# Causal attention: the score matmuls and the side work share one ring of seven PSUM banks, and a diagonal tile's maximum is one masked instruction

## What was changed

Banks 0 to 5 and 7 become one ring, used in TensorE's program order by by-query tiles, by-key tiles and side work alike; each user waits for the taking of the one seven places before it. The semaphore for side results is split in two, one for those taken by ScalarE and one for those taken by VectorE, and the waits for particular side results are written out. The maximum of a diagonal by-query tile, a plain reduction over its full columns and a masked one over its last 128 before, becomes one masked instruction over all its columns, with a wider mask; `part_max` has two parts in place of three.

```diff
     @staticmethod
+    def taker(r, i):
+        return "act" if CausalPlan.sides(r)[i] in ("q0", "q1", "v0", "v1") else "dve"
+    @staticmethod
+    def sides_taken(engine, r, i):
+        return sum(CausalPlan.taker(s, j) == engine for s in CausalPlan.ROUNDS if s <= r
+                   for j in CausalPlan.sides(s) if s < r or j < i)
+    @staticmethod
+    def bank_users():
+        users = []
+        for r in CausalPlan.ROUNDS:
+            for i in range(CausalPlan.SETS):
+                for h in range(4):
+                    if 0 <= r + 1 < CausalPlan.GROUPS:
+                        users.append(("seen", r + 1, i, h))
+                    if 0 <= r < CausalPlan.GROUPS:
+                        users.append(("keyed", r, i, h))
+                if i in CausalPlan.sides(r):
+                    users.append(("side", r, i, 0))
+        return users
...
-        mask, out_w = sb("mask", [P, P]), sb("out_w", [P, 4, P])
+        mask, out_w = sb("mask", [P, CH]), sb("out_w", [P, 4, P])
-        part_max, unused = sb("part_max", [P, 2, 4, 4, 3]), sb("unused", [P, 3, P])
+        part_max, unused = sb("part_max", [P, 2, 4, 4, 2]), sb("unused", [P, 8, CH])
...
-        side = bank(7)
         out_bank = bank(6)
+        RING = (0, 1, 2, 3, 4, 5, 7)
+        users = plan.bank_users()
+        nth = {user: n for n, user in enumerate(users)}
+
+        def ring_bank(*user):
+            return bank(RING[nth[user] % len(RING)])
...
+        def side_taken(r, i):
+
+            engine = plan.taker(r, i)
+            return side_left[engine], plan.sides_taken(engine, r, i) + 1
...
+            def ring_free(*user):
+
+                if nth[user] >= len(RING):
+                    kind, g, i, h = users[nth[user] - len(RING)]
+                    if kind == "seen":
+                        pe.wait_ge(seen_left, seen_unit(g, i, h) + 1)
+                    elif kind == "keyed":
+                        pe.wait_ge(exped, keyed_unit(g, i, h) + 1)
+                    else:
+                        pe.wait_ge(*side_taken(g, i))
+
             def by_query(g, i, h):
 
-                unit = seen_unit(g, i, h)
-                if unit >= 3:
-                    pe.wait_ge(seen_left, unit - 2)
+                ring_free("seen", g, i, h)
                 t, c = plan.BY_QUERY[i]
                 n, _ = plan.width(False, i)
-                pe.matmul(bank(unit % 3)[:, 0:n], queries[rows(h), g % 3, t * P:(t + 1) * P], keys[rows(h), g % 3, c * CH:c * CH + n],
+                pe.matmul(ring_bank("seen", g, i, h)[:, 0:n], queries[rows(h), g % 3, t * P:(t + 1) * P], keys[rows(h), g % 3, c * CH:c * CH + n],
                           start=True, stop=True).then_inc(seen, 1)
 
             def by_key(g, i, n):
 
-                unit, h = keyed_unit(g, i, n), (n + 2) % 4
-                if unit >= 3:
-                    pe.wait_ge(exped, unit - 2)
+                h = (n + 2) % 4
+                ring_free("keyed", g, i, n)
                 c, kt = plan.BY_KEY[i]
                 m, _ = plan.width(True, i)
-                pe.matmul(bank(3 + unit % 3)[:, 0:m], keys[rows(h), g % 3, kt * P:(kt + 1) * P], shifted[rows(h), g % 2, (c + 1) * CH - m:(c + 1) * CH],
+                pe.matmul(ring_bank("keyed", g, i, n)[:, 0:m], keys[rows(h), g % 3, kt * P:(kt + 1) * P], shifted[rows(h), g % 2, (c + 1) * CH - m:(c + 1) * CH],
                           start=True, stop=True).then_inc(keyed, 1)
 
             def weigh(g, i):
...
 
             def side_work(r, i):
                 work = plan.sides(r)[i]
-                if plan.side_count(r, i):
-                    pe.wait_ge(side_left, plan.side_count(r, i))
+                side = ring_bank("side", r, i, 0)
+                ring_free("side", r, i, 0)
                 if work in ("turn_late", "turn_early"):
                     g, half = (r, 1) if work == "turn_late" else (r + 1, 0)
                     pe.wait_ge(max_ready, 2 * g + half + 1)
...
                         mm = pe.transpose(side[:, t * P:(t + 1) * P], wide_inverse[:, c, t, :], consts["ident"])
                 else:
                     b, c = (r - 4) // 4, int(work[3])
+                    pe.wait_ge(*side_taken(r, 7))
                     for k in range(4):
                         mm = pe.matmul(side, out_w[:, k, :], normed[:, k, c * CH:(c + 1) * CH], start=(k == 0), stop=(k == 3))
                 mm.then_inc(side_made, 1)
 
             for r in plan.ROUNDS:
                 for i in range(SETS):
-                    if 0 <= r + 1 < G and i in (0, 4):
-
-                        pe.wait_ge(side_left, plan.side_count(r - 1, 5))
+                    if 0 <= r + 1 < G and i == 0:
+
+                        pe.wait_ge(*side_taken(r - 1, 2))
+                        pe.wait_ge(*side_taken(r - 1, 4))
                     if 0 <= r < G and i == 0:
-                        pe.wait_ge(side_left, plan.side_count(r - 1, 5) + 1)
+                        pe.wait_ge(*side_taken(r - 1, 5))
                     if 0 <= r < G and i == 4:
-                        pe.wait_ge(side_left, plan.side_count(r, 0) + 1)
+                        pe.wait_ge(*side_taken(r, 0))
+                        if r % 4 == 0:
+                            pe.wait_ge(*side_taken(r - 1, 9))
                     for h in range(4):
                         if 0 <= r + 1 < G:
                             by_query(r + 1, i, h)
...
-                act.activation(probs[:, at % PLACES, h, 0:m], bank(3 + unit % 3)[:, 0:m], ACT.Exp).then_inc(exped, 1)
+                act.activation(probs[:, at % PLACES, h, 0:m], ring_bank("keyed", g, i, n)[:, 0:m], ACT.Exp).then_inc(exped, 1)
...
-                scores = bank(unit % 3)
+                scores = ring_bank("seen", g, i, h)
                 mine = part_max[:, t // 4, t % 4, h, :]
                 dve.wait_ge(seen, unit + 1)
-                plain = n - P if diagonal else n
-                if plain:
-                    ins = dve.tensor_reduce(mine[:, c:c + 1], scores[:, 0:plain], AX.X, ALU.max)
-                    ins.then_inc(seen_left if not diagonal else part_maxed, 1)
                 if diagonal:
-                    dve.tensor_tensor_reduce(unused[:, unit % 3, :], scores[:, n - P:n], mask[:], 1.0, NEG, ALU.add, ALU.max,
-                                             accum_out=mine[:, 2:3]).then_inc(seen_left, 1)
+                    dve.tensor_tensor_reduce(unused[:, unit % 8, 0:n], scores[:, 0:n], mask[:, CH - n:CH], 1.0, NEG, ALU.add, ALU.max,
+                                             accum_out=mine[:, c:c + 1]).then_inc(seen_left, 1)
+                else:
+                    dve.tensor_reduce(mine[:, c:c + 1], scores[:, 0:n], AX.X, ALU.max).then_inc(seen_left, 1)
...
-        "mask": np.where(t[None, :] > t[:, None], NEG, 0.0).astype(np.float32),
+        "mask": np.concatenate([np.zeros((P, CH - P)), np.where(t[None, :] > t[:, None], NEG, 0.0)], 1).astype(np.float32),
```

More of the change, by code:

```diff
@@ L1071, in causal_attention @@
         primer = sb("primer", [P, 1])
[L1072 to L1076, removed]
+        (loaded, updates, updated, cleared, primed, seen, seen_left, max_ready, keyed, exped, cut, weighed,
+         outs_left, side_made, widened) = (
+            sem(n) for n in ("loaded", "updates", "updated", "cleared", "primed", "seen", "seen_left", "max_ready",
+                             "keyed", "exped", "cut", "weighed", "outs_left", "side_made", "widened"))
+        side_left = {"act": sem("side_left_act"), "dve": sem("side_left_dve")}
         sources = [(base[n], f"base_{n}") for n in parts] + [(down[n], f"down_{n}") for n in parts] + [(up[n], f"up_{n}") for n in parts]
@@ L1210, in leave_outs @@
                 if g:
-                    act.wait_ge(side_left, plan.side_count(g - 1 + c, 7 if c else 11) + 1)
+                    act.wait_ge(*side_taken(g - 1 + c, 7 if c else 11))
                 act.activation(outs[:, c, :], out_bank, ACT.Copy).then_inc(outs_left, 1)
@@ L1216, in leave_side @@
                 act.wait_ge(side_made, plan.side_count(r, i) + 1)
+                side = ring_bank("side", r, i, 0)
                 c = int(work[1])
                 if work[0] == "q":
-                    act.activation(queries[:, (r + 2) % 3, c * CH:(c + 1) * CH], side, ACT.Identity, bias=q_one[:], scale=SCALE).then_inc(side_left, 1)
+                    act.activation(queries[:, (r + 2) % 3, c * CH:(c + 1) * CH], side, ACT.Identity, bias=q_one[:], scale=SCALE).then_inc(side_left["act"], 1)
                 else:
                     act.activation(values[:, ((r + 1) // 4) % 2, 4 * c:4 * c + 4, :, 1:9], side.rearrange("p (t h d) -> p t h d", h=H, d=8),
-                                   ACT.Copy).then_inc(side_left, 1)
+                                   ACT.Copy).then_inc(side_left["act"], 1)
             for r in plan.ROUNDS:
@@ L1245, in widen @@
             def widen(g, c):
-                pool.wait_ge(side_left, plan.side_count(g + c, 6 if c else 10) + 1)
+                pool.wait_ge(*side_taken(g + c, 6 if c else 10))
```

(10 more changed lines are left out.)

## The program it belongs to

```python
q, k, v = (_lora(x, W, A, Bm).reshape(B, T, H, DH).transpose(0, 2, 1, 3) for ...)
s = jnp.einsum('bhqd,bhkd->bhqk', q, k) / math.sqrt(DH)
alibi = slopes[:, None, None] * (i - j)
mask = jnp.triu(jnp.full((T, T), -jnp.inf, dtype=jnp.float32), 1)
s = s + alibi[None] + mask
p = jax.nn.softmax(s, axis=-1)
o = jnp.einsum('bhqk,bhkd->bhqd', p, v).transpose(0, 2, 1, 3).reshape(B, T, E)
return o @ Wp.T
```

## Baseline

| What | Value |
|---|---|
| time, median of 3 runs | 7089.53 us (7079.86 to 7106.87) |
| the profiled execution | 7083.17 us, span 7081.3 us |
| PE busy | 6649.9 us (94%) |
| DVE busy | 4856.6 us (69%) |
| ACT busy | 3501.3 us (49%) |
| POOL busy | 3197.4 us (45%) |
| this attention | about 2640 to 3500 us of the span |

### Profiler output for the unedited kernel

The page is one execution under the profiler, slowest core; times in us unless marked ns, Lnnn a source line. Parts: engine busy times, 40 slices in busy tenths (PEclk is TensorE's granted clock), DMA queues, the critical chain, the costliest instruction groups (busy, mean ns, idle before and its releaser), DMA issues. The chain is left out here.

```text
span 7081.3 us, 195662 instructions
## 1 busy us (share of the span) xinstructions
PE 6649.9 (94%) x80134; PEld 3787.1 (53%) x80134; DVE 4856.6 (69%) x10360; ACT 3501.3 (49%) x6403; POOL 3197.4 (45%) x1555
## 2 busy tenths in 40 slices
PE   7998999989989999999979999999999999999998
PEld 3444444444444444444346666666666666666665
DVE  5676666666643335556468888888888888888885
ACT  3454445445433333444445555555555555555554
POOL 1101100110110000111168888888888887888885
PEclk9999999999989988999989999999999999999998
DMA  0000000000000000000022222222222222222222
GB/s 35 4 1 1 4 1 1 4 1 1 1 25 0 0 9 1 1 1 1 1 60 47 49 66 51 46 68 50 48 63 54 46 62 56 48 47 71 46 48 58
DMA packets 334510, 208.62 MB, mean 29 GB/s; under 512 B 240520, under 2 KB 268848, under 8 KB 333248
## 3 DMA queue, kind: packets, MB, share of 16 engines
q1 hardware_dynamic: 333632, 196.17, 11.5%
HBM read 39.70 MB, written 2.10 MB: 6 GB/s over the span
## 5 line engine op out<-in xcount | busy, mean ns | idle before, releaser
L1624 POOL TENSOR_TENSOR D_roped<-D_by_cos,D_by_sin 128x1024 f32<-128x1024 f32 x388 | 917.8, 2366 | 541.1 <-DVE D_by_sin L1944 505.3
L1626 POOL TENSOR_TENSOR D_rnorm<-D_norm_c,const_minus_half 128x16 f32<-128x16 f32 x388 | 1130.2, 2913 | 43.9 <-DVE D_norm_c L1955 43.9
L488 DVE TENSOR_REDUCE A_att_part_max<-A_psum 128x1 f32<-128x512 f32 x1024 | 660.8, 686 | 193.8 <-PE A_psum L372 193.3
L1630 POOL TENSOR_TENSOR D_roped<-D_roped,D_rnorm 128x1024 f32<-128x1024 f32 x388 | 738.6, 1904 | 55.9 <-POOL D_rnorm L1626 0.4
L478 POOL TENSOR_TENSOR A_att_inverse_wide<-A_att_inverse,A_att_one 128x512 f32<-128x512 f32 x64 | 66.6, 1040 | 1530.9 <-DVE A_att_inverse L499 1530.9
L381 PEld LDWEIGHTS A_psum<-const_ident,A_att_probs 128*128 128x128 f32 x4096 | 441.9, 142 | 429.1 <-issue 259.2
L1949 DVE TENSOR_REDUCE D_norm<-D_square 128x8 f32<-128x512 f32 x776 | 510.9, 678 | 183.9 <-ACT D_square L1879 176.8
L446 ACT ACTIVATE A_att_probs<-A_psum,A_att_neg_max 128x1024 f32<-128x1024 f32 x512 | 566.1, 1110 | 92.6 <-DVE A_att_neg_max L493 92.6
L381 PE MATMUL A_psum<-const_ident,A_att_probs 128*128 128x128 f32 x4096 | 569.6, 281 | 34.2 <-DVE A_att_probs_t L432 20.2
L449 ACT ACTIVATE A_att_probs_t<-A_psum 128x512 f32<-128x512 f32 x512 | 305.0, 596 | 581.3 <-PE A_psum L381 581.3
L372 PE MATMUL A_psum<-A_k_all,A_q_all 64*128 64x512 f32 x2048 | 528.7, 636 | 47.1 <-ACT A_att_probs L446 41.6
(11 more groups left out here) (260 smaller groups left out, 13250.5 us busy)
## 6 DMA issues: line engine op xcount, KB each, us to landing
D_values<-D_values SPq DMA_DIRECT2D x1544, 64.0 KB, 2.0
D_k_t<-D_k_t SPq DMA_DIRECT2D x386, 64.0 KB
D_x_chunk<-D_xb SPq DMA_DIRECT2D x98, 128.0 KB, 2.6
D_x_tile<-D_xa SPq DMA_DIRECT2D x390, 32.0 KB
D_table<-local_rotary SPq DMA_DIRECT2D x14, 640.0 KB, 7.3
B_w<-gated_w SPq DMA_DIRECT2D x2, 2048.0 KB, 10.3
D_q_w<-local_qkv SPq DMA_DIRECT2D x7, 512.0 KB, 3.5
D_k_w<-local_qkv SPq DMA_DIRECT2D x7, 512.0 KB, 5.3
```

Of the source, the lines that this page charges most:

```text
L488: dve.tensor_reduce(self.part_max[:, h, c:c + 1], self.scores[h][:, c * CH:(c + 1) * CH], AX.X, ALU.max).then_inc(self.part_maxed, 1)
L1624: pool.tensor_tensor(roped[:, which, :], by_cos[:, which, :], by_sin[:, which, :], ALU.add).then_inc(cos_sin_added, 1)
L1626: pool.tensor_tensor(rnorm[:, which, :], norm2_c[:, which, :], consts["minus_half"][:, 0:H], ALU.pow).then_inc(rnorm_made, 1)
L1630: pool.tensor_tensor(heads, heads, rnorm[:, which, :].unsqueeze(2).to_broadcast([P, H, DH]), ALU.mult).then_inc(qk_normed, 1)
```

## On the chip

The edit saved 1.9% of the run time.

| What | Before | After |
|---|---|---|
| time, median | 7090.90 us (4 runs) | 6956.03 us (4 runs, 6946.71 to 6959.52) |
| profiled span | 7081.3 us | 6955.5 us |
| DVE instructions | 10360 | 9976 |
| this attention, first to last matmul | 2624.1 to 3540.3 = 916.2 us | 2622.7 to 3404.3 = 781.6 us |

The ratio is 0.9814 (95% interval 0.9802 to 0.9827): 1.9% faster, 134.9 us by the medians. The attention stage alone is 134.6 us shorter. It began 1.4 us earlier, the norm behind it took 1.5 us less and the last stage, which the change does not touch, 11.7 us more in these two profiles (3500.6 against 3488.9 us), which is why the spans differ by only 125.8 us.

The account below looks back on a forecast made before the run. TensorE's stream, busy 95.97 us in 100 but held by bank waits, was taken to set the time. Savings of 74 plus about 10 less about 20 us left about 65, giving 7025 us, range 6970 to 7080.

Parts of the forecast that it names:

- the mechanism: Steady attention sets: fourth by-query matmul needs only earlier side work, last by-key matmul the first maximum; about 0.8 us less where widths differ.
- the size of the sum: Steady attention rounds: savings over the twelve pairs of widths estimated at 4.65 us a group, 74 us for sixteen.
- twelve differences: Estimated savings per set of a group, one for each pair of query and key widths, from 0 to 0.8 us.
- the end rounds: First and last rounds of the attention, with only one kind of score: could add about 10 us of savings.
- The deduction of 20 us for side results taken late: Attention ring: about 20 us taken off the gain because side results that VectorE takes late now hold a ring bank.
- The coupling of ScalarE to VectorE through the ring: Late VectorE delays ScalarE's exponentials; half a microsecond lost in 100 of 192 sets, about 7140 us; slower by over 0.5%: 0.08.
- The masked instruction: Maximum of diagonal units: saves perhaps 0.07 us of VectorE work per unit, mostly inside the waits for banks.
- 74 + 10 - 20: Attention gain: 74 us for sixteen groups, about 10 for first and last rounds, about 20 off for late side results; about 65.

## Review

### Why the time fell by twice what was forecast

(A round has twelve sets of score matmuls. Rounds 0 to 14 make by-query tiles of one group and by-key tiles of another in turns; round -1 makes by-query tiles only, round 15 by-key tiles only.)

**The main cause.** The seven-bank ring made nearly the whole gain: with it and the old two-part maximum the kernel took 6957.1 us beside 7080.3 us, and the stage 795.4 us where it took 916.2 before and 781.6 after; with the masked instruction and the old banks the kernel took 7075.6 us, which is no measurable change. The gain of 134.6 us in this stage has two nearly equal parts. Rounds 0 to 14, where both kinds of scores run, gave 70.7 us; the stretch before them, 36.7 us, and the last round with what follows, 27.2 us, gave 63.9 us. Of the first part round 0 has 6.9 us, 2.3 us more than a later round, and ran its first 19 us at half the clock before.

**Steady rounds: the mechanism held, and so did the size of the sum.** The forecast was that the fourth by-query matmul of a set would no longer wait for the set's first maximum, nor the last by-key matmul for the set's first exponential, and that this would save 4.65 us a round, as the sum of twelve differences by pairs of widths. The traces show 49.8 us for a plain round before and 45.2 after, 4.6 us less, and 63.8 us over fourteen rounds. The sets forecast to lose 0.8, 0.25, 0.4, 0.8, 0, 0.7, 0 and 0.4 us lost 0.75, 0.27, 0.27, 0.70, 0.01, 0.69, 0.01 and 0.60. Of the last four, forecast at 0, 0.1, 0.4 and 0.8, the first two measured 0.59 and -0.41 and the others 0.42 and 0.70. For the first two of these the forecast was off by 0.59 and 0.51 us in opposite directions; that these misses cancel is luck, and no run shows the reason of either. Putting the by-query wait back alone made the round 48.2 us and restored the sets where the by-key tile is narrow, and most of one where both are wide; putting the by-key wait back alone made it 47.8 us and restored those where it is wide. A ring of six with the side work apart, in which these waits are as before, left fourteen rounds at 722.4 us, exactly the time before. Merging the rings as such does nothing here; which result stands seven places back does.

The waits did not go away. Over rounds 1 to 14 TensorE's weight loads waited 114.8 us for maxima before and 101.8 us after. What changed is that a short matmul, or an equally long one, now stands behind the wait. The same 4569 matmul records then took 655.1 us of TensorE's busy time in place of 690.2, and its idle time fell from 32.2 to 3.5 us. By these figures, which rest on modelled ends, more than half of the gain is matmuls of different heads overlapping better, which the busy share of 95.97 us in 100 did not show.

A blocked fourth by-query matmul holds up the by-key one behind it in TensorE's program, whose bank may be free. In the trace before, the by-key matmul starts after the blocked one in every steady set with wide queries (by-query at 2916.64, by-key at 2916.65, the weighing at 2917.69). The Trainium skill states this order in "TensorE: Matmul & The Clock Gate", section "Part 3: Packing small matmuls — row/col tiling": matmuls start and end strictly in order, also those in different rows of the array. The trace agrees in the starts of those sets (2916.64 and 2916.65); its ends are modelled and show nothing on this.

**The step that failed: the end rounds, put at "about 10 us", gave 63.9 us.** Two things were missed there. First, in a round with one kind of scores three banks become seven at once for that kind, where a mixed round goes from six to seven. The first set of round 15, at full clock in both kernels, fell from 3.44 to 1.66 us, and the first two from 7.10 (the last 1.1 us of it at half the clock) to 3.92 us. A ring of six, side work apart and old maximum kept, also took 3.92 us for these two; it made the whole kernel 7033.5 us beside 7080.3 and took 25.0 us off the stretch before round 0 and 23.6 us off the last. Of the 36.7 us before round 0, 5.4 are not round -1's but the start and the side work ahead of it: 16.3 us before, 16.4 with the ring of six, 10.8 after. Second, TensorE's granted clock was 0.5 (1.2 GHz) through all of round -1 before (it was so from 2609.6 to 2715.4 us) and for 34.1 us in three stretches of the last round and what follows. After, it was 1.0 (2.4 GHz) from 2630.3 us on but for 10.2 us, and 1.0 throughout the last round. That the busy share of that first round was still 53.80 us in 60 hid this: the share does not tell of the clock, which stands in a column of its own.

How much the clock alone gave is known only roughly. With twelve matmuls that nothing reads added to round -1 of the kernel before, and ten to its last round, the clock of round -1 went to 1.0 from 2650.4 us, 14.0 us after the round began; it took 47.9 us in place of 55.8, and round 0 49.3 in place of 55.4, 14.0 us less, in one trace of each kernel. The whole time did not follow: 7072.3 us (median of ten) beside 7071.2, where the interval (0.9991 to 1.0020) leaves room for 6.4 us less at most; in the last round the added matmuls cost 2.0 us. So a share of the clock of about 14 us is an estimate from two traces, and not shown by the times. With the ring, round -1 takes 24.5 us, so the waits of three banks weigh more; the exact split stays open, as no run here had full clock, three banks and no extra work. The Trainium skill's rule in "TensorE: Matmul & The Clock Gate", section "Part 1: The HAM clock gate (the "warmup" mystery)", is that the throttled state is the default and activity releases it. The trace agrees in kind: with the same scores and banks, round -1 stayed at 0.5 (1.2 GHz) throughout in the kernel before, and went to 1.0 (2.4 GHz) in it with the added matmuls.

**The deduction of 20 us for side results taken late was wrong.** It was to cover VectorE holding a ring bank with a side result. Rounds 1 to 14 gained 63.8 us net, 4.56 us each, against 4.65 without any deduction (the forecast counted sixteen such rounds, there are fifteen). For the keys, the side result taken by VectorE for which the score matmuls' weight loads waited most, the stage shows 5.5 us in 29 waits. The coupling of ScalarE to VectorE through the ring, feared at 7140 us, did come in one form: by-key matmuls, and with them the exponentials, now wait for maxima, 81.7 us in all (2640 to 3360 us), and the side work's weight loads wait for exponentials, 60.9 us over its four largest rows. It cost nothing on balance, as the rounds fell by nearly what the twelve differences had given.

**The masked instruction, put at 0.07 us in VectorE work per diagonal unit, was rightly called minor.** From one maximum over 512 columns to the next VectorE took 0.675 us with two instructions and 0.612 us with one, 0.06 us less (medians; at 128 columns, where there was one instruction already, nothing). It saved 3.6 us over fourteen rounds with the old banks and 5.6 us (664.2 to 658.6) with the ring, and neither shows clearly in the whole time. 384 instructions less on VectorE were worth little there, as VectorE was busy for 58.76 us in 100.

The sum, rounds and ends together: 70.7 + 63.9 = 134.6 us, where about 65 had been forecast from 74 + 10 - 20.

### What to carry to other kernels

Write down, for each matmul of a set, which result has to be taken before it may start, and put the shortest matmul behind the latest of these; one more place in the ring can move that wait to another matmul, while a mere merger of two rings that take turns changed nothing (722.4 us both times). Price filling and draining rounds apart from the steady ones: there one kind of work has the whole shared pool to itself, which before it had only a part of, and the granted clock may be half. Read the clock column beside each busy share before scaling a gain by rounds, and compare the busy time of the same work in two traces, as overlap that is lost counts as busy.

### What the runs showed of the hardware

TensorE, working on and off between waits for banks, stayed at a granted clock of 0.50 through the whole round with by-query tiles only (55.8 us), though it counts as busy for 53.80 us in 60; with the ring of seven the same round ran at 1.0 but for 3.4 us, and with one matmul a set added that nothing reads it went to 1.0 after 14.0 us. Matmuls of four heads in different rows of the array overlap, so a share of busy time near 100 is not yet full: the same 4569 matmul records at a clock of 1.0 took 690.2 us of busy time in one order of waits and 655.1 us in another, by their modelled ends.

Masked maxima over 512 columns from PSUM took 687 ns, the plain reduction 683 ns and the one over 128 columns 287 ns, so the mask costs no time per column; reading the accumulator adds 83 ns, most of it overlapped (maxima followed each other every 0.61 us).
